# GpSimd's tap products issued in four pieces each, its key sums and key products in two

### What is the reference?

```python
# attention layer (twice), 8 heads of 64
h = shift_token(x)
q, k, v = jnp.split(h @ wqkv, 3, axis=-1)
q = l2norm(q) * qs
k = l2norm(k) * ksc
q = q * cos * scale + rotate_half(q) * sin * scale
k = k * cos / scale + rotate_half(k) * sin / scale
o = local_attention(q, k, v)              # softmax over a window of 128 keys
x = x + o @ wo                            # then layernorm, gate and up, gelu, down
...
# last block: w1 (512x128) rounded to -1, 0, 1, then a depthwise convolution
# over the tokens, conv_w (512, 1, 3)
hidden = bit_linear(x, w1)
hidden = depthwise_conv1d(hidden, conv_w, conv_b)
```

### What was edited?

Each of the eight operations named in the title is issued as several operations on neighbouring columns. A tap product becomes four of 128 columns, a key sum two of 256, a key product two of 256 (four heads each). The waits stand before the first piece, and the semaphore is raised by the last one, as before. The data, the order of steps and all other engines' programs are the same; GpSimd issues 14 instructions more.

```diff
@@ -685,15 +685,19 @@
 
             def rotated_sum(l, b, part):
                 pool.wait_ge(*banks.taken("qk"[part], l, b))
-                pool.tensor_tensor(t_cos[:, b, part, :], t_cos[:, b, part, :], t_sin[:, b, part, :], ALU.add).then_inc(
-                    pool_sum_ready.sem, 1)
+                for x in range(2):
+                    piece = slice(256 * x, 256 * x + 256)
+                    last = pool.tensor_tensor(t_cos[:, b, part, piece], t_cos[:, b, part, piece], t_sin[:, b, part, piece], ALU.add)
+                last.then_inc(pool_sum_ready.sem, 1)
 
             def normalised_keys(l, b):
                 pool.wait_ge(*rnorm_ready.after(l, b, 1))
                 pool.wait_ge(*summed_by(l, b, 1))
-                pool.tensor_tensor(per_head(kn[:, b, :]), per_head(t_cos[:, b, 1, :]),
-                                   rnorm[:, b, HEADS:].unsqueeze(2).to_broadcast([128, HEADS, DH]),
-                                   ALU.mult).then_inc(pool_kn_ready.sem, 1)
+                for x in range(2):
+                    piece, heads = slice(256 * x, 256 * x + 256), slice(HEADS + HALF * x, HEADS + HALF * x + HALF)
+                    last = pool.tensor_tensor(per_head(kn[:, b, piece]), per_head(t_cos[:, b, 1, piece]),
+                                              rnorm[:, b, heads].unsqueeze(2).to_broadcast([128, HALF, DH]), ALU.mult)
+                last.then_inc(pool_kn_ready.sem, 1)
 
             def normalised(l, b, s):
                 for p in range(2):
@@ -711,7 +715,10 @@
             def tap_weights(k):
                 pool.wait_ge(ternary_ready, 1)
                 pool.wait_ge(taps_loaded, 16)
-                pool.tensor_tensor(tap_w[:, k, :], q1[:, :], tap_w[:, k, :], ALU.mult).then_inc(taps_ready, 1)
+                for x in range(4):
+                    piece = slice(128 * x, 128 * x + 128)
+                    last = pool.tensor_tensor(tap_w[:, k, piece], q1[:, piece], tap_w[:, k, piece], ALU.mult)
+                last.then_inc(taps_ready, 1)
 
             def output_scale(b, x):
                 if x == 0:
```

### What does the profiler show before the change?

The page is one execution under the profiler, slowest core; times in us unless marked ns, Lnnn a source line. Parts: engine busy times, 40 slices in busy tenths (PEclk is TensorE's granted clock), DMA queues, the critical chain, the costliest instruction groups (busy, mean ns, idle before and its releaser), DMA issues.

```text
span 105.4 us, 1986 instructions; the slowest of 8 cores (102.8 to 105.4 us)
## 1 busy us (share of the span) xinstructions
PE 93.8 (89%) x616; PEld 64.8 (61%) x616; DVE 75.3 (71%) x256; ACT 57.7 (55%) x168; POOL 40.5 (38%) x61
## 2 busy tenths in 40 slices
PE   6969889989998998798999999989879999997960
PEld 2347466533573566496765477667668888775740
DVE  3223834589998995999998998878666647885360
ACT  0412120045647969693768829998345684456640
POOL 5320000227893728202099997997122200220000
PEclk9999995899999999999999999999999999999998
DMA  2899999992000000000000000000000000000001
GB/s 53 163 287 345 305 272 269 345 322 121 0 0 0 3 0 0 6 0 0 0 0 0 3 6 3 0 0 1 0 6 0 0 0 0 6 0 0 0 0 53
DMA packets 2827, 6.77 MB, mean 64 GB/s; under 512 B 353, under 2 KB 1661, under 8 KB 2561
## 3 DMA queue, kind: packets, MB, share of 16 engines
q1 hardware_dynamic: 2076, 5.78, 17.7%
q10 hardware_dynamic: 741, 0.87, 3.5%
HBM read 6.52 MB, written 0.13 MB: 63 GB/s over the span
## 4 chain that ended last, share of the span: by engine, by line
PE 39%; DVE 31%; ACT 16%; issue 6%; DMA 3%; POOL 1%; DVEq 0%; POOLq 0%
ACT prob L1213 8%; DVE ssq L894 4%; DVE t_cos L907 4%; DMA x<-x_in 3%; PE bank L1608 3%; DVE t_sin L908 3%; PE bank L1768 3%; ACT L1328 2%; DVE smax L927 2%; PE bank L1585 2%; PE bank L1507 2%; PE bank L1617 2%; PE bank L1575 2%; PE bank L1363 1%; PE bank L1364 1%
## 5 line engine op out<-in xcount | busy, mean ns | idle before, releaser
L678 POOL TENSOR_TENSOR rstd<-meanvar,minus_half 128x1 f32<-128x1 f32 x10 | 5.5, 555 | 38.3 <-DVE meanvar L740 29.4
L684 POOL TENSOR_TENSOR rnorm<-ssqc,minus_half 128x8 f32<-128x8 f32 x8 | 13.1, 1644 | 6.9 <-DVE ssqc L896 6.9
L1213 ACT ACTIVATE prob<-bank,nmax,rnorm 128x128 f32<-128x128 f32 x32 | 14.2, 467 | 2.8 <-DVE nmax L937 2.7
L702 POOL TENSOR_TENSOR prob<-prob,rinv 128x256 f32<-128x256 f32 x14 | 8.3, 613 | 5.3 <-DVE rinv L945 5.3
L1363 PE MATMUL bank<-zeros 128*128 128x512 bf16 x20 | 9.4, 468 | 1.0 <-DVE zeros L1142 1.0
L1364 PE MATMUL bank<-zeros 128*128 128x512 bf16 x20 | 9.3, 467 | 0.0
L1507 PE MATMUL bank<-wqk_weights,yT 128*128 128x512 f32 x16 | 8.4, 617 | 0.4 <-ACT yT L1183 0.3
L1188 ACT ACTIVATE sq<-bank 128x512 f32<-128x512 f32 x8 | 4.8, 598 | 4.0 <-PE bank L1507 4.0
L1213 ACT ACTIVATION_READ_ACCUMULATOR prob<-bank,nmax,rnorm 128x1 f32 x32 | 6.8, 214 | 0.0
L1768 PE MATMUL bank<-tap_w,ydT 128*128 128x256 f32 x24 | 5.7, 385 | 0.6 <-ACT ydT L1281 0.6
L894 DVE TENSOR_REDUCE ssq<-sq 128x8 f32<-128x512 f32 x8 | 5.4, 680 | 1.0 <-ACT sq L1188 1.0
(11 more groups left out here) (284 smaller groups left out, 236.1 us busy)
## 6 DMA issues: line engine op xcount, KB each, us to landing
wqk_weights<-weights_in SPq DMA_DIRECT2D x1, 1536.0 KB, 17.4
wv_weights<-weights_in SPq DMA_DIRECT2D x1, 1024.0 KB, 10.7
tap_w<-rows_in SPq DMA_DIRECT2D x1, 768.0 KB, 10.9
w_weights<-weights_in SPq DMA_DIRECT2D x1, 682.0 KB, 13.1
wqk_weights<-weights_in SPq DMA_DIRECT2D x1, 512.0 KB, 8.2
q<-weights_in SPq DMA_DIRECT2D x2, 256.0 KB, 10.7
cst<-constants_in ACTq DMA_DIRECT2D x1, 320.0 KB, 6.4
cst<-constants_in ACTq DMA_DIRECT2D x1, 256.5 KB, 5.1
```

Source lines behind the costliest of these rows:

```text
L684: pool.tensor_tensor(rnorm[:, b, heads], ssqc[:, b, heads, 0], minus_half[:, :], ALU.pow).then_inc(rnorm_ready.sem, 1)
L702: pool.tensor_tensor(prob[:, b, s, 2 * p:2 * p + 2, :], prob[:, b, s, 2 * p:2 * p + 2, :], rinv[:, b, n:n + 2].unsqueeze(2).to_broadcast([ ...
L1213: last = act.activation(prob[:, b, s, h, :], banks.of("sim", l, b, s)[:, h * 128:h * 128 + 128], ACT.Exp, bias=nmax[:, b, n:n + 1], scale= ...
```

### What were the times without the change?

| what | value |
|---|---|
| time, median of 3 runs | 106.25 us (105.92 to 106.42) |
| profiled execution: its time, and the span of its slowest core | 107.22 us, 105.4 us |
| TensorE busy | 93.8 us (89%) |
| VectorE busy | 75.3 us (71%) |
| ScalarE busy | 57.7 us (55%) |
| GpSimd busy | 40.5 us (38%) in 61 instructions |
| the chain that ended last | PE 39%, DVE 31%, ACT 16%, POOL 1% of the span |
| tap products, 128x512, x3 | 1268 to 1275 ns, at 54.20, 67.91 and 71.76 us |
| key sums, 128x512, x3 | 1269 to 1279 ns, at 26.00, 55.42 and 59.89 us |
| key products, 128x512, x2 | 1042 ns, at 27.41 and 56.85 us |

### Faster or slower?

Change in run time: +0.62%.

The kernel after takes 107.02 us (median of 20 runs), the kernel before, run beside it, 106.31 us (median of 20). The ratio is 1.0062, with a 95% interval of 1.0035 to 1.0090: slower by about 0.66 us. The ratio is that of the means without the slow executions (115.11 and 108.66 us before, 107.66 us after), so it is not quite the quotient of the medians.

The account below looks back on a forecast made before the run. The prediction took GpSimd to bound the kernel where the change acts, in the second layer up to its inverse norms. Its terms 0.40 + 0.35 + 0.05 = 0.80 us on 106.25 gave 107.0 us, range 106.2 to 107.6 us.

Parts of the forecast that it names:

- What a piece costs: GpSimd's split operations: +0.42 us for a tap in four pieces, +0.15 for a key product and +0.14 for a key sum in halves.
- The lateness up to the norm: Second layer, GpSimd up to the inverse norms of the first scores: one tap, two key sums, one key product, together 0.85 us.
- The forecast's way to end not slower: Unwaited GpSimd pieces overlap like the first memsets, adding perhaps 0.4 us, which the slack takes: 106.35 us; chance of faster 0.08.
- The slack before the norm is needed: Second layer: first inverse norm ends about 62.74, is used at 63.19; slack 0.45 us, so 0.40 us of lateness is left.
- The tap in front of batch 1's exponentials: Second layer: this tap ends just where batch 1's products begin, at 69.16; another 0.42 us on their path, 0.35 counted.
- The first layer: First layer: the split operations add at most 0.05 us, since VectorE bounds it there.

### Why was the prediction right in sum and wrong in its terms?

The forecast was 107.0 us and slower; the kernel takes 107.02, 0.66 us more than before. The main cause: each added GpSimd instruction costs 0.14 us, GpSimd has no idle time in front of the inverse norm that the second layer's first exponentials need, and so this norm comes 0.83 us late, of which 0.52 us reach the exponentials and the end; another 0.13 us are lost in the first layer, by the pieces of its key sum and key product. With the first tap product moved to where GpSimd idles, its four pieces kept, the stretch from the second layer's first inverse norm to its first exponentials shrinks from 11.32 to 10.91 us (10.80 before). Of the steps, the first below was right and the other three were mis-sized; that the sum came out nearly right is in part luck:

- *What a piece costs.* Forecast: +0.42 us for a tap in four, +0.14 for a sum and +0.15 for a product in two. Measured: +0.43, +0.14 and +0.14, or 0.14 us for each instruction more (the forecast's own working for the product, twice 0.59 less 1.04, gives 0.14 as well). The lateness up to the norm, forecast 0.85 us, is 0.83. The Trainium skill, GPSIMD Engine Reference, section 3.1 (Elementwise, side-by-side cycle accounting), gives about 156 ns as the dispatch of a VectorE instruction and says that GpSimd's has two software steps for VectorE's one. By the measurement an added GpSimd instruction, issued right behind another, costs no more than that VectorE figure: 0.14 us. The forecast's way to end not slower was that the pieces overlap as GpSimd's first memsets do, which start 0.04 us apart; the four pieces of a tap start 0.41 us apart, so it was closed.
- *The slack before the norm is needed.* Forecast 0.45 us, read from the estimated end of the norm (62.74) to the start of the instruction that uses it (63.19). It is 0.31 us: VectorE's use starts 1.76 us after the norm's start (62.00 to 63.76), not 1.62, since the way from one engine to the other takes 0.14 us. This term was mis-sized, 0.40 for 0.52 us.
- *The tap in front of batch 1's exponentials.* Forecast 0.35 us on the path; it is zero. With this tap alone issued whole, the rest as in the kernel after, the kernel takes 106.99 us (1.0079 of the kernel before, for 1.0062), and the stretch from the exponentials to the layernorm of batch 0 is 10.30 us either way. The products behind it do start later: 70.10 us for 69.16, 0.94, of which 0.57 is the shift of everything from before. But their results are turned by TensorE and then copied by VectorE and ScalarE, and both of these come to the copies late by their own order: VectorE after the last inverse sum, ScalarE after a table load of 1.28 us. The timeline of the kernel after shows both.

```profile
71.52 0.17 DVE L952 RECIPROCAL rinv<-rsum 128x2 f32<-128x2 f32 x1 [0.71 <-ACT prob L1220]
71.60 0.40 DVE L1027 COPY out_turned<-bank 128x256 f32<-128x256 f32 x1
...
71.90 1.28 ACT L1335 ACT_TABLE_LOAD   x1
71.92 0.68 DVE L1017 COPY probT<-bank 128x512 f32<-128x512 f32 x1
...
73.48 0.59 ACT L1228 ACTIVATE probT<-bank 128x512 f32<-128x512 f32 x1
```

  The reader sees VectorE idle until ScalarE's exponentials give the sum, then two copies in a row, and ScalarE's copy behind its table load. In the kernel before VectorE's copy of `probT` starts at 71.35 and ScalarE's at 72.91, both 0.57 us earlier: neither moved by more than everything else did. The error was to take "GpSimd starts these products just when the tap ends" for "the kernel waits for these products".
- *The first layer.* Forecast at most 0.05 us, since VectorE bounds it; it is 0.13 (7.92 to 8.05 us from the first inverse norm to the first exponential). The reading of the timelines: the keys' way through TensorE was nearly as long as VectorE's and is now the longer one. Key product, transposes, copy and scores move together. The kernel before has

```profile
28.60 0.63 PE L1518 MATMUL bank<-cst,kn 128*128 128x128 f32 x4 [0.23 <-POOL kn L694]
...
30.08 1.16 PE L1547 MATMUL bank<-kT,qT 64*128 64x128 f32 x16
...
31.39 0.68 DVE L927 TENSOR_REDUCE smax<-bank 128x4 f32<-128x512 f32 x1
```

  and the kernel after

```profile
28.82 0.63 PE L1525 MATMUL bank<-cst,kn 128*128 128x128 f32 x4 [0.43 <-POOL kn L698]
...
30.25 1.16 PE L1554 MATMUL bank<-kT,qT 64*128 64x128 f32 x16
31.44 0.69 DVE L934 TENSOR_REDUCE smax<-bank 128x4 f32<-128x512 f32 x1
```

  The transposes start 4.51 us after the layer's first norm (24.31), before it was 4.22 (24.38); the scores end 7.10 after it and were 6.86, and the row maxima start at 7.13 for 7.01. A change of the clamp to a form that isn't held left the 8.05 as they are, so the small hold of the clamp here (0.23 us for 0.17) isn't the cause. With the sums and products alone in halves it is 8.05 us too, with the taps alone in pieces 7.92. That TensorE's way is what makes the 0.12 us was not tried by a run of its own.

The errors have opposite signs and cancelled in part: 0.35 us too much for the tap, 0.12 + 0.08 us too little for the slack and the first layer; 0.80 forecast, 0.66 measured. That is the luck in it.

And one cause was not in the forecast at all: VectorE's 8-column clamp (the lower bound that it puts on the squared norms, ahead of the inverse norm) is held while a GpSimd product runs. With the taps alone in pieces, GpSimd's key product whole and 0.42 us later, the clamp took 0.60 us for 0.19 and made most of that kernel's 0.40 us; the same clamp in a form that takes 0.17 us beside the same product left 0.10. In the kernel after it took 0.31 us, as the product's first half ended sooner, and that 0.12 us is hidden: with the unheld clamp the stretch stayed at 11.33 us, because VectorE's next key product waits for a late GpSimd sum, and both come before the late norm. So two ways lead to the exponentials, through VectorE and through GpSimd's norms, the longer one counts, and halving the product shortened the hold while it lengthened the other way. This is why the parts (0.41 and 0.40 us) don't add to the whole (0.67).

### What carries over to other kernels?

Price a split by the fixed cost of an instruction, here 0.14 us on GpSimd, times the instructions added between two waits, and follow it to the wait that ends last: only there, less the slack, it counts, and the slack is read to the consumer's start less what the hand-over between the engines takes, here about 0.14 us. An operation that starts just when another ends isn't thereby on the path; look at what reads its result and what that reader's own order holds it for. A small VectorE instruction can be held by a long GpSimd instruction, here a clamp of 8 columns, and the hold can cost more than the lateness that one looks for (0.30 of 0.40 us). Another form of the same step removed the hold in this kernel, 0.17 us for 0.60; cutting GpSimd's product in two left 0.31 us and cost 0.14 us of GpSimd's time.

### What did the runs show of the hardware?

- The hold. VectorE's `tensor_scalar` from SBUF to SBUF, 128x8, takes 0.17 us alone and up to 0.60 us when it is issued while GpSimd multiplies two SBUF tensors; it ends 0.03 us after that GpSimd instruction, in three kernels (56.86 for 56.83, 56.65 for 56.62, 57.27 for 57.24). When the product is cut in two and the clamp is issued beside its first half, the hold ends with that half (58.09 us, the half at 58.06). A reduction doing the same work takes 0.17 us beside the product. The Trainium skill, SBUF — State Buffer, section "Who interferes with whom", says that VectorE in a two-port mode, which `tensor_scalar` can enter, and GpSimd block each other for the whole instruction while `tensor_reduce` never contends; the times of the clamp and of the reduction agree with both, though no trace shows in which mode the clamp ran. Not every `tensor_scalar` is held: four of a single column (row maximum times norm, SBUF to SBUF), issued in the kernel before beside GpSimd's tap product, took 0.20 to 0.21 us each and ended at 69.01 us, the product at 69.18.
- The same section says that a VectorE instruction with two SBUF inputs contends with a GpSimd instruction that reads SBUF. Beside GpSimd's short sum of 128 columns (66.15 to 66.60 us in the kernel before) the 4-column `nmax`, which has two such inputs, took 0.35 us for 0.16. But beside GpSimd's inverse norms (a power of 8 columns, 1.65 us, running from 61.12 to 64.36 us) VectorE's key product at 61.86 us took its usual 0.69 us and `nmax` at 63.19 us 0.16. Here the measurement decides: that long GpSimd instruction held neither, nor the clamp at 61.78 us (0.17 us). Why it doesn't was not tried; it reads only 8 columns.
- Between its events the kernel repeats to 0.09 us or better across cores, while the runs' times spread by over 1 us (105.95 to 107.66 us for the kernel after). Effects of 0.1 us could be read from the traces' stretches where the intervals of the times were 0.6 to 0.9 us wide.
